# Values staged through five tiles and stored for all head pairs, and the projection's bias moved to TensorE

### Which function is being tuned?

```python
# attention: T = 2048 queries, K = 6404 keys, C = 512, H = 16, hd = 32
q = (layernorm(x) @ Wq + bq).reshape(1, T, H, hd);  kv = (ctx @ Wkv + bkv).reshape(1, K, 2, H, hd)
k, v = kv[:, :, 0], kv[:, :, 1]                  # then all as (1, H, rows, hd), q scaled by hd ** -0.5
q = _fq_sym(q, axis=-1)                          # round(x / s) * s with s = max|x| / 127
k = _fq_sym(k, axis=-1)
v = _fq_sym(v, axis=2)                           # one scale per column of v, over all 6404 keys
attn = softmax(einsum('bhqd,bhkd->bhqk', q, k))
attn = _fq_unsigned(attn, axis=-1)               # 0..255, scale from the row's maximum
x = x + (einsum('bhqk,bhkd->bhqd', attn, v) as (T, C)) @ Wp + bp
# feed-forward on layernorm(x): bf16 layernorm, two MX-quantised products with biases b1 and b2, tanh gelu
x = x + ffn(layernorm(x))
```

### What does the change do?

The values no longer stay in SBUF. Each tile goes through one of five staging tiles, ScalarE takes its absolute value, VectorE joins it to the running maximum, and all 16 heads are stored to DRAM in pairs of heads. Heads 0 and 1 are loaded back and rounded in preparation; heads 2 and 3 go the way of the later ones, through GpSimd. The first two heads' keys and half of their queries are loaded in preparation, the other half at its end and at the start of attention. On GpSimd the rounding of later values is cut in half steps, over rows 3 to 14 of a head in place of rows 7 to 12, and stands ahead of the unpacking. The projection's bias is split in three bf16 parts beside the other two and added by a matmul; GpSimd's additions of it to x go. The first four tiles of x are loaded in the last head, and the epilogue's other loads are put in another order.

```diff
-EARLY_HEADS = 4
 GROUP = 2
+EARLY_HEADS = GROUP
...
+    V_TILES, Q_TILES = 5, 4
+    bias = view(F + 2 * C)[0:BIAS_ROWS]
...
+    v_tile = view(V_TILES * C).rearrange("p (u c) -> p u c", c=C)
...
+            def store_values(t):
+                sp.wait_ge(v_taken, t + 1)
+                sp.dma_start(v_dram[:, :, place(t), :].rearrange("g p c -> p g c"),
+                             v_tile[:, t % V_TILES, :].rearrange("p (g c) -> p g c", c=GROUP * HD)).then_inc(
+                                 v_stored[t % V_TILES], 16)
...
+            for i in range(V_TILES):
+                sp.wait_ge(v_stored[i], 16 * ((KT + V_TILES - 1 - i) // V_TILES))
+            sp.wait_ge(b_stored, 16)
+            sp.wait_ge(w_bytes, PIECES)
+            sp.dma_start(v_first.rearrange("p t c -> p (t c)"),
+                         v_dram[0].rearrange("p t c -> p (t c)")).then_inc(v_first_loaded, 16)
+
             for t in range(HALF_Q, QT):
...
+                store_query(t)
+                if t == HALF_Q + 1:
+                    sp.wait_ge(k_stored[0], 16 * ((PAIRS + 2) // 2))
+                    sp.wait_ge(k_stored[1], 16 * ((PAIRS + 1) // 2))
+                if HALF_Q + 1 <= t <= HALF_Q + 2:
+                    load_keys(t - HALF_Q - 1)
...
+                if HALF_Q + 3 <= t <= HALF_Q + 4:
+                    load_queries(t - HALF_Q - 3, 0, head_loaded[t - HALF_Q - 3])
+            for i in range(Q_TILES):
+                sp.wait_ge(q_stored[i], 16 * (QT // Q_TILES))
+            load_queries(0, 1, late_q_loaded[0])
...
+                act.wait_ge(v_taken, t + 1)
+                after_first(act, vmax_done, t - 1)
+                nc.scalar.activation(vabs[0:r, t % 2, :], v_tile[0:r, t % V_TILES, :], ACT.Abs).then_inc(vabs_ready, 1)
                 act.wait_ge(rest_ready, t + 1)
                 nc.scalar.activation(parts[0:r, 1, :], rest1[0:r, :], ACT.Copy).then_inc(mid_ready, 1)
...
             def take_values(t):
                 r = rows(t)
-                if t == BIAS_TILE:
-                    dve.wait_ge(b_stored, 16)
-                if t == W_TILE:
-                    dve.wait_ge(w_turned, 2 * PIECES)
+                if t >= V_TILES:
+                    dve.wait_ge(v_stored[t % V_TILES], 16 * (t // V_TILES))
+                    dve.wait_ge(vabs_ready, t - V_TILES + 1)
...
-            def largest_values(t):
-
-                for first, last in GROUPS.get(t, ()):
-                    some = v32[:, first:last, :].rearrange("p t c -> p c t")
-                    dve.wait_ge(v_taken, t + 1)
-                    steps.then_wait(nc.vector.tensor_reduce(largest[:], some, AX.X, ALU.max, apply_absolute_value=True))
-                    steps.then_wait(nc.vector.tensor_tensor(v_scale[:], v_scale[:], largest[:], ALU.max))
-                    if t == FULL:
-                        dve.sem_inc(vmax_done, 1)
+            def largest_value(t):
+                r = rows(t)
+                dve.wait_ge(vabs_ready, t + 1)
+                after_first(dve, vmax_done, t)
+                nc.vector.tensor_tensor(v_scale[0:r, :], v_scale[0:r, :], vabs[0:r, t % 2, :],
+                                        ALU.max).then_inc(vmax_done, 1)
...
             def value_bytes(h):
-                after_first(dve, v16_ready, h - 1)
-                nc.vector.tensor_tensor(v8[:, h % 2], of_head(h), inverse_of(h, KT), ALU.mult).then_inc(v8_ready, 1)
+                if h == 0:
+                    dve.wait_ge(v_first_loaded, 16)
+                nc.vector.tensor_tensor(v8[:, h], of_head(h), inverse_of(h, KT), ALU.mult).then_inc(v8_ready, 1)
...
-    ROUND_AT, ROUND_PARTS, RELOAD_AT = 7, 6, 14
+    ROUND_AT, ROUND_PARTS, RELOAD_AT = 3, 6, 15
...
+                    if last and t == 1:
+
+                        assert h % 2 == 1 and 4 * C <= K // 2
+                        act.wait_ge(scores_ready, h * QT * NCH)
+                        act.dma_start(arena[:, 0:4 * C].rearrange("p (t c) -> p t c", c=C),
+                                      A.x[0:4 * P, :].rearrange("(t p) c -> p t c", p=P)).then_inc(x0_loaded, 16)
...
             for row in range(ROWS):
-                maximum_and_unpack(row, row % 2)
-                head, part = row // QT + 1, row % QT - ROUND_AT
-                if EARLY_HEADS <= head < H and 0 <= part < ROUND_PARTS:
-                    round_values(head, part)
+                maximum(row, row % 2)
+                head, step = row // QT + 1, row % QT - ROUND_AT
+                if EARLY_HEADS <= head < H and 0 <= step < 2 * ROUND_PARTS:
+                    round_values(head, step)
+                if row >= 1:
+                    unpack(row - 1, 1 - row % 2)
...
-            def add_bias(k):
-                if k % 4 == 0:
-                    pool.wait_ge(x_loaded[k // 4], 16)
-                nc.gpsimd.tensor_tensor(x1[:, k, :], x1[:, k, :], bp, ALU.add).then_inc(xb_ready, 1)
-
...
                 for j in range(CC):
-                    last = nc.tensor.matmul(ps_p[:], aT[:, k % 2, j, :], wp[:, j, :],
-                                            start=(j == 0), stop=(j == CC - 1))
-                last.then_inc(p_ready, 1)
+                    nc.tensor.matmul(ps_p[:], aT[:, k % 2, j, :], wp[:, j, :], start=(j == 0), stop=False)
+                if k == 0:
+                    pe.wait_ge(set_up, 6)
+                    pe.wait_ge(parts_loaded, 16)
+                nc.tensor.matmul(ps_p[:], ones[:], parts[:, F + C:F + 2 * C], start=False, stop=True).then_inc(p_ready, 1)
```

More of the change, by code:

```diff
@@ L94, with prepare @@
 WORDS = 13
-def prepare(nc, A, ident, identf, arena, scales, v_column, inv_v, q_dram, k_dram, v_dram, late_v_dram, weights):
+def prepare(nc, A, ident, identf, arena, scales, v_column, inv_v, q_dram, k_dram, v_dram, first, weights):
     K, T, C, F, H, HD = A.K, A.T, A.C, A.F, A.H, A.HD
@@ L126, in prepare, with view @@
     w1_dram, w2_dram, bias_dram = weights
-    v32 = arena.rearrange("p (t c) -> p t c", c=C)
+    k_parts, q_rep, v_head, head_loaded, late_q_loaded = first
     def place(t):
         return t // 2 + t % 2 * WORDS if t < BYTE_TILES else t
-    def late_places(first, words, dt=F32):
-        v = arena[:, first:first + words]
+    at = [K]
+    def view(words, dt=F32):
+        v = arena[:, at[0]:at[0] + words]
+        at[0] += words
         return v if dt == F32 else v.bitcast(dt)
[L139 to L149, removed]
+    BIAS_STEP = 4
+    V_TILES, Q_TILES = 5, 4
+    bias = view(F + 2 * C)[0:BIAS_ROWS]
+    mid, b_parts = (view((F + 2 * C) // 2, BF16)[0:BIAS_ROWS] for i in range(2))
+    w = [view(PIECE) for i in range(2)]
+    wq8, wi = view(PIECE // 4, I8), view(PIECE // 2, BF16)
+    v_tile = view(V_TILES * C).rearrange("p (u c) -> p u c", c=C)
+    stage = view(2 * 3 * CC * P).bitcast(BF16).rearrange("p (u n k) -> p u n k", u=2, k=2 * P)
+    vabs = view(2 * C).rearrange("p (u c) -> p u c", c=C)
+    v8 = view(GROUP * KT * HD // 4, I8).rearrange("p (h t d) -> p h t d", h=GROUP, d=HD)
+    assert at[0] <= KT * C
+    assert KT * GROUP * HD <= (F + 2 * C) * 2 + PIECE
+    v_first = arena[:, K:K + KT * GROUP * HD].rearrange("p (t c) -> p t c", c=GROUP * HD)
     with Phase(nc, "p") as ph:
@@ L239, in heads_beside @@
         def heads_beside(t):
-            n = t - HALF_Q - 2
-            return range(n, n + 1) if 0 <= n < EARLY_HEADS else range(0)
+            h = t - HALF_Q - 2
+            return [h] if 0 <= h < EARLY_HEADS else []
         def x_tile(t):
@@ L697, in _ @@
                 take_values(t)
-                largest_values(t)
+                if t >= 1:
+                    largest_value(t - 1)
+                if t == FULL:
+                    largest_value(t)
                 if piece_at(t, 1) is not None:
@@ L723, in _, with attention @@
             dve.wait_ge(column_taken, 1)
-def attention(nc, A, arena, q_dram, k_dram, v_dram, late_v_dram, inv_v, scales, attn, v_column, wp, vectors, wp_loaded):
+def attention(nc, A, arena, q_dram, k_dram, v_dram, inv_v, first, scales, attn, v_column, wp, vectors, wp_loaded, x0_loaded):
     T, K, C, H, HD = A.T, A.K, A.C, A.H, A.HD
@@ L860, in rows_of_head @@
             def rows_of_head(h, slot, loaded):
-                pe.wait_ge(head_loaded[slot], loaded * 144)
+                pe.wait_ge(head_loaded[slot], FIRST_LOADS if h < 2 else FIRST_LOADS + (loaded - 1) * 144)
                 for i in range(2):
@@ L865, in rows_of_head @@
                         if t == LAG:
-                            if h < EARLY_HEADS:
-                                pe.wait_ge(v_loaded[slot], loaded * 16)
-                            else:
+                            if h >= EARLY_HEADS:
                                 pe.wait_ge(v_rounded, (h - EARLY_HEADS + 1) * ROUND_PARTS)
                         row_of_scores(h * QT + t, t, u, slot, 1 - slot if t < LAG else slot)
+                if h < 2:
+                    for t in range(4, QT):
+                        if t == QT // 2:
+                            pe.wait_ge(late_q_loaded[h], 48)
```

(51 more changed lines are left out.)

143 lines of the change are left out of this document (61 added, 82 removed).

### What does the profiler show before the change?

One profiled execution on the slowest core, in us unless ns is written; L12 is line 12 of the kernel. 1 busy time (PEld: TensorE's weight loads), 2 busy tenths in 40 slices (PEclk: granted clock), 3 DMA queues, 4 the chain that ended last, 5 costly groups with the idle time before them and its releaser, 6 DMA issues. The chain is left out here.

```text
span 2735.8 us, 52956 instructions
## 1 busy us (share of the span) xinstructions
PE 2249.1 (82%) x20003; PEld 1193.3 (44%) x20020; DVE 2492.6 (91%) x3592; ACT 1983.4 (72%) x1813; POOL 1419.5 (52%) x1855
## 2 busy tenths in 40 slices
PE   8899899968888888788888788888887777867886
PEld 4444454424444444444444444444444444433443
DVE  6998667879999999999999999999999999957997
ACT  3344333458888888888888888888988888864665
POOL 2432222136556575666757667675775758552001
PEclk9999999967677777777777876787777888779999
DMA  7565445489999999999999999999999999991000
GB/s 228 123 146 114 89 97 120 90 190 175 197 177 202 203 181 197 181 197 185 191 210 180 193 200 193 192 183 211 178 197 194 189 195 175 180 213 43 16 16 27
DMA packets 1389368, 442.13 MB, mean 162 GB/s; under 512 B 1323924, under 2 KB 1364372, under 8 KB 1387576
## 3 DMA queue, kind: packets, MB, share of 16 engines
q1 hardware_dynamic: 1378472, 397.08, 76.7%
q10 hardware_dynamic: 10736, 43.11, 6.3%
HBM read 78.99 MB, written 42.35 MB: 44 GB/s over the span
## 5 line engine op out<-in xcount | busy, mean ns | idle before, releaser
L888 DVE TENSOR_SCALAR_CACHE_REDUCE arena<-a_ps_s 128x1281 f32<-128x1281 f32 (+1 forms) x1280 | 1826.3, 1488 | 46.1 <-PE a_ps_s L833 38.1
L940 ACT ACTIVATE arena<-arena,a_bias,a_row_scale 128x3328 uint8<-128x3328 f32 (+1 forms) x512 | 1560.4, 3048 | 257.4 <-POOL a_bias L1003 255.7
L833 PE MATMUL a_ps_s<-arena,a_q_rep 96*128 96x512 bf16 (+2 forms) x3840 | 1232.4, 443 | 325.0 <-DVE arena L888 290.7
L846 PEld LDWEIGHTS a_ps_o<-a_v_head,a_nT 128*128 128x128 f16 x13056 | 529.6, 103 | 295.2 <-issue 160.9
L833 PEld LDWEIGHTS a_ps_s<-arena,a_q_rep 96*128 (+1 forms) x3840 | 314.6, 109 | 767.8 <-DVE arena L888 417.8
L1010 POOL CAST a_nT<-arena 128x1664 int16<-128x1664 uint8 x256 | 401.8, 1570 | 352.3 <-DMA arena<-arena 349.5
L846 PE MATMUL a_ps_o<-a_v_head,a_nT 128*128 128x32 f16 x13056 | 518.8, 183 | 43.4 <-POOL a_nT L1011 39.8
L1011 POOL CAST a_nT<-arena 128x1664 int16<-128x1664 uint8 x256 | 402.9, 1574 | 0.0
L358 POOL TENSOR_TENSOR p_rest<-p_kq,p_parts 128x512 f32<-128x512 f32 (+1 forms) x51 | 88.8, 1742 | 317.2 <-ACT p_parts L468 317.2
L999 POOL TENSOR_SCALAR a_row_max<-a_row_max,a_part_max 128x1 f32<-128x1 f32 x256 | 92.2, 360 | 246.6 <-DVE arena L888 229.3
L388 PE MATMUL p_ps_k<-p_wkv,p_ctxT 128*128 128x512 f32 (+1 forms) x408 | 190.3, 611 | 0.0
(11 more groups left out here) (151 smaller groups left out, 1943.0 us busy)
## 6 DMA issues: line engine op xcount, KB each, us to landing
k_parts_transposed<-p_stage SPq DMA_DIRECT2D x25, 768.0 KB, 7.0
p_ctx<-in_ctx_dram SPq DMA_DIRECT2D x25, 512.0 KB, 5.8
arena<-k_parts_transposed ACTq DMA_DIRECT2D x48, 240.1 KB, 4.0
late_values<-arena SPq DMA_DIRECT2D x51, 192.0 KB, 6.9
a_late_v<-late_values ACTq DMA_DIRECT2D x6, 1632.0 KB, 9.6
arena<-in_L_ffn_W_dram SPq DMA_DIRECT2D x8, 1024.0 KB, 8.1
arena<-k_parts_transposed ACTq DMA_DIRECT2D x48, 160.1 KB, 3.8
a_q_rep<-q_transposed ACTq DMA_DIRECT2D x48, 128.0 KB, 5.4
```

The lines of the kernel that those rows point to most:

```text
L833: last = nc.tensor.matmul(ps_s[:, b, n0:n0 + w], q, k_parts[0:3 * HD, slot, start[c] + n0:start[c] + n0 + w], start=True, stop=True)
L846: last = nc.tensor.matmul(ps_o[:, u, 0:HD], nT[:, u, j, :], v_head[:, v_slot, j, :], start=(j == 0), stop=(j == KT - 1))
L888: nc.vector.tensor_scalar(s_row[:, u, start[c]:start[c] + size[c]], ps_s[:, (u + c) % 2, 0:size[c]], 1.0, None, ALU.mult, ALU.max, accum_o ...
L940: nc.scalar.activation(out, s_row[:, u, keys_of_half[half]], ACT.Exp, scale=row_scale[:, u, 0:1], bias=bias[:, u:u + 1], accum_out=zsum[:, ...
```

### How fast was the old version?

| What | Value |
| --- | --- |
| time before, median of 3 runs | 2727.17 us |
| lowest to highest | 2725.52 to 2740.77 us |
| profiled execution, its own time | 2737.58 us |
| span of the profiled execution | 2735.8 us |
| TensorE, share of the span busy | 82% |
| VectorE | 91% |
| ScalarE | 72% |
| GpSimd | 52% |
| last VectorE instruction of preparation ends | 551.3 us |
| first score chunk on VectorE | 564.62 us |
| last scaling of a head on GpSimd starts | 2442.92 us |

### What happened to the run time?

The kernel now needs 1.3% less time.

The changed kernel took 2695.95 us (median of four runs, 2691.36 to 2704.11) beside 2729.48 us for the kernel before (2725.52 to 2740.77): a ratio of 0.9874 with a 95% interval of 0.9835 to 0.9913. It is 33.5 us, or 1.2%, faster. The forecast was 2708 us with a range of 2688 to 2731: the range held the time, but the likeliest case, within 1%, did not come, though the interval's upper end still lies in it; the gain was larger than the sum.

A forecast was written before the change was run, and what follows sets the result against it. Preparation was taken to run at TensorE's pace and attention to be bound by VectorE, whose work there stays. Terms 12 + 7 - 4 + 4 = 19 us gained give 2708 us, range 2688 to 2731.

The forecast's parts named there:

- the likeliest case: Whole kernel: a time within 1% of the kernel before, chance 0.64, beside 0.29 for faster by over 1% and 0.07 for slower.
- The first term: Preparation: spreading VectorE's bursts takes back a third of TensorE's 33.5 us idle ahead of the key parts' turning, 12 us gained.
- The other three: First seam 7 us gained, reload of heads 0 and 1's values 4 us lost, epilogue 4 us gained.
- Frees 20 us of VectorE: Preparation: 51 maxima, 35 us in all, replace 13 reductions and 13 maxima of 46.3 and 9.0 us, freeing 20 us.
- The seam: Preparation into attention: loading head 0's keys and queries earlier cuts VectorE's 10.73 us wait to about 4, 7 us gained.
- The reload: End of preparation: values of heads 0 and 1 return from DRAM late, 7.5 us less two conversions of 1.86 us, 4 us lost.
- The epilogue's term: Epilogue: the vanished GpSimd additions gain 4 us; the early x brings nothing at the first addition.
- The feared way: Preparation's ring of five value tiles: VectorE waiting 1 us for a store in each of 46 tiles, TensorE following, about 2755 us.

### Why the gain was larger than forecast

**What was forecast and what came.** The forecast added four terms: 12 us from steadier VectorE work in preparation (a third of the 33.5 us that TensorE stood idle ahead of the turning of the key parts), 7 us at the seam into attention, minus 4 us for reloading the first heads' values, and 4 us in the epilogue: 19 us gained. Measured were 33.5 us in the medians. The direction was right, and so was the mechanism in the main, that a burst on VectorE makes the next tile's key parts late. The first term was mis-sized by half: no row gave the share of a third, and the term left out the slower clock behind a wait; half of the idle time came back, 16.6 us, and 8.8 us by the clock. The other three missed by 1 to 3 us each, all to the same side, so the range held without misses that cancel.

**The main cause: the column maximum of the values, taken one tile at a time and one tile late.** Put alone into the kernel before, on the signed values and with nothing else of the change, it shortened preparation by 26.0 us (551.1 to 525.1) and the kernel from 2725.75 to 2704.58 us, a ratio of 0.9922 (0.9897 to 0.9946). The whole change shortened preparation by 23.3 us. The grouped reductions used to stand between two tiles' key work, 4.4 to 5.4 us at a stretch with their maximum, and where weight instructions followed, the key parts came late to TensorE:

```profile
118.72 1.44 PE L418 MATMUL p_ps_t<-ident,p_parts 128*128 128x128 bf16 x12 [7.33 <-POOL p_parts L361]
...
258.37 3.75 DVE L599 TENSOR_REDUCE p_largest<-arena 128x512 f32<-128x2048 f32 x1
262.15 0.69 DVE L600 TENSOR_TENSOR p_v_scale<-p_v_scale,p_largest 128x512 f32<-128x512 f32 x1
...
266.44 0.69 DVE L568 TENSOR_TENSOR p_kf<-p_ps_k,p_bkv 128x512 f32<-128x512 f32 x1
...
270.44 2.28 DVE L618 SCALAR_TENSOR_TENSOR arena<-arena,p_inverse 128x2048 int8<-128x2048 f32 x1
270.54 3.19 POOL L358 TENSOR_TENSOR p_rest<-p_kq,p_parts 128x512 f32<-128x512 f32 x1 [9.16 <-ACT p_parts L468]
...
273.76 0.63 ACT L470 ACTIVATE p_parts<-p_rest 128x512 bf16<-128x512 f32 x1 [3.30 <-POOL p_rest L358]
...
275.93 0.73 ACT L497 ACTIVATE p_stage<-p_ps_t 128x512 bf16<-128x512 bf16 x1
...
276.71 1.46 PE L418 MATMUL p_ps_t<-ident,p_parts 128*128 128x128 bf16 x12 [6.64 <-ACT p_stage L497]
```

These are from the timeline of the kernel before. The keys of the second of the two waits were projected by 262.1 us and taken only at 266.44, behind the reduction, its maximum and the first weight instructions. Then GpSimd's subtraction, which started 0.10 us behind a weight product, took 3.19 us (1.16 in another tile), and ScalarE, which the forecast named as late, waited 3.30 us for it. Five such waits of 2.5 to 7.3 us make up 26.7 of the 33.5 us; four of them stand in the tile right after a grouped reduction, where VectorE took the keys 3.9 to 7.7 us late. With the maximum alone taken tile by tile and one tile late, the keys of these four tiles were taken 2.2 us late at most. After the whole change the longest wait is 4.9 us, and the sum 16.9 us.

**Two parts were missed in the size.** First, half of the wait came back, 16.6 us, not a third. Second, a wait costs more than its length, because TensorE's clock falls behind it. From 104 to 111 us, ahead of the 7.33 us wait, the granted clock was 1.00, from 118.5 to 121 us, behind it, 0.50, and the twelve transposes took 1.44 us; where TensorE had not waited long they take 0.83. From 20 us to the last tiles the granted clock was 0.97 before and 1.00 after. The two stretches of 50 us that lost most, before and after (PEclk is the first figure behind the count):

```profile
100.00:150.00 50.00, 41.76 (x172) 0.90 0.55 136
250.00:300.00 50.00, 43.12 (x170) 0.93 0.46 103
```

```profile
100.00:150.00 50.00, 44.94 (x182) 0.97 0.60 153
250.00:300.00 50.00, 47.71 (x205) 1.00 0.41 90
```

So part of those stretches ran at 1.2 GHz, the half clock, before, and less of them after. The same matmuls took less time, for example those of the keys (before, then after):

```profile
L388 PE MATMUL p_ps_k<-p_wkv,p_ctxT 128*128 128x512 f32 (+1 forms) x400 | 185.0, 606 | 0.0
```

```profile
L406 PE MATMUL p_ps_k<-p_wkv,p_ctxT 128*128 128x512 f32 (+1 forms) x400 | 180.4, 594 | 0.0
```

That is 4.6 us (3.3 in a second execution of the changed kernel); with the turning of the key parts (44.6 to 42.2) and of the context (31.8 to 30.0) it is 8.8 us. Waits and clock together, 25.4 us, are near the 24.5 us by which TensorE's turning of the last whole key tile came earlier (504.55 to 480.05 us).

**"Frees 20 us of VectorE" was not the reason for the first half.** With the maxima after each tile's own values VectorE spent more on them than before (61.7 us in place of 55.3), and preparation was still 14.0 us shorter; with them in bunches at the old places (54.2 us) it was 3.3 us longer. So for these 14.0 us it is the place of the work that decides, not the amount. For the other 12.1 us, which came with the lag of one tile, the runs do not part the two, since the lag also freed VectorE for 26.1 us.

**The one tile of lag changes the order in which VectorE and GpSimd start.** With the maximum of the tile just written, 27 of 51 started 0.01 to 0.06 us behind GpSimd's subtraction and took 1.64 to 1.69 us; the others started ahead of it and took 0.69. The maximum of the tile before, in one tile's timeline, started 0.10 us ahead and took 0.68 us. Over 51 tiles that is 61.7 or 35.6 us, and preparation was 12.1 us shorter. GpSimd's work behind the keys did not end sooner (8.10 us in the mean from the taking of the keys to the end of the second subtraction, 8.18 with the lag); VectorE took the keys sooner, 50.4 us in sum behind their projection in place of 69.5. The Trainium skill, page "SBUF — State Buffer", section "Who interferes with whom", states that a VectorE instruction with two SBUF inputs contends with a GpSimd instruction that reads SBUF, and that the order of issue decides who blocks; the trace agrees, with 1.68 us when GpSimd is first and 0.69 us when VectorE is.

**The seam was sized right.** From preparation's last VectorE instruction to the first score chunk it took 13.5 us before and 5.2 after, 8.3 us gained where 7 were forecast. With the loads put back alone it took 12.3 us. This gain is inside the scatter of the time: that kernel took 2696.23 us, the changed one 2695.95.

**The reload cost less than feared.** The values of heads 0 and 1 now go through DRAM, and loading them back was expected to hold VectorE for 7.5 us. The load was issued 4.2 us after the last store of values (491.9 to 496.1 us), where the forecast put 6 us without naming a row, and landed 6.6 us after its issue, where it put 9.6; VectorE waited 2.68 us. With two conversions of 1.86 us fewer, the stretch of the last six query tiles grew by 1.0 us in all (29.7 to 30.7 us from the end of the values' reciprocal to the last instruction), where 4 were forecast.

**The epilogue's term was about right in size, its reason likely but not shown for each part.** 4 us were forecast, for GpSimd's additions of the bias that go. The profiled pair gained 6.9 us; five executions with the old epilogue took 288.8 to 290.9 us, six with the new one 282.6 to 286.9, 5.3 us less in the mean. The first addition did wait for TensorE and not for x (8.10 us after, 7.94 before). With x loaded late alone the first output came 0.7 us later, with the bias on GpSimd alone 1.5 us, both inside the scatter of over 2 us; with both, 4.1 us later. Then GpSimd's additions fall into the stretch in which VectorE makes the first small statistics: 128x4 instructions took 1.00 and 0.67 us there, and up to 1.19 in the kernel before, in place of 0.16.

**The feared way did not come, but lies near.** The forecast's way to a slower kernel was VectorE waiting for the stores of the staging tiles. With five it waited for none. With three it waited 14 times, 66.5 us in all, preparation took 576.2 us, and the kernel 2743.05 us, slower than before the change.

**Attention stayed.** The rounding's new place on GpSimd showed no effect (2692.1 us with the old place, 2692.42 with the new). Attention's length scatters by 16 us between two executions of the same program, more than any term of the forecast. Five executions with the old attention took 1863.0 us in the mean, eight with the new 1856.7, in ranges that overlap; what share of the 33.5 us it has is open.

### What carries over to other kernels?

When the engine that sets the pace idles a little in sum, look at its longest waits one by one, and at the long instructions of the other engines that stand ahead of them: here five waits made up 26.7 of 33.5 us, and 13 bursts of VectorE work, 55 us in all, cost preparation 14.0 us more than 51 short instructions of 62 us in all. Feed a VectorE instruction that competes with GpSimd from inputs that are ready early, so that it starts ahead, and then see what the next instruction pays: here a weight product took 3.12 us in place of 2.29. Price a TensorE wait with the slower clock behind it. Size a staging ring by the store's issue and landing, since two tiles fewer turned a gain of 1.2% into a loss of 0.6%.

### What was not expected of the hardware?

A start 0.02 us too late made a 0.69 us VectorE instruction take 1.68 us, in 27 of 51 tiles. Cutting a VectorE product of 2.28 us (3.1 beside GpSimd) into four made it 4.4 us: in the product looked at, two pieces took 1.65 and 1.56 us beside GpSimd's two subtractions, the others 0.60. And attention, with the same program, took 1861.6 us in one execution and 1845.8 us in another, of which the cause is open.
